# Rotary products on the unscaled rows of q and k, with the norm's factor last, and reordered feed-forward ends

**Profiler page.** One profiled execution on the slowest core, in us unless ns is written; L12 is line 12 of the kernel. 1 busy time (PEld: TensorE's weight loads), 2 busy tenths in 40 slices (PEclk: granted clock), 3 DMA queues, 4 the chain that ended last, 5 costly groups with the idle time before them and its releaser, 6 DMA issues.

```text
span 773.6 us, 15013 instructions; the slowest of 8 cores (766.5 to 773.6 us)
## 1 busy us (share of the span) xinstructions
PE 705.0 (91%) x5252; PEld 591.7 (76%) x5252; DVE 539.3 (70%) x1657; ACT 441.6 (57%) x1009; POOL 418.8 (54%) x471
## 2 busy tenths in 40 slices
PE   7798898978889999999998988999899999999987
PEld 6466686866778877887876766889778988887865
DVE  3978765749746776876769888664976567767645
ACT  1545783534756545765654556855487445666572
POOL 3766662519534656766505756535853237776520
PEclk9979999989999999999999999999999999999999
DMA  6940203022202067985200002000400124865300
GB/s 148 246 125 1 83 1 83 1 70 74 82 1 78 1 147 162 235 214 120 54 0 28 2 0 83 2 1 13 131 2 21 37 76 104 200 146 123 82 4 27
DMA packets 72386, 58.16 MB, mean 75 GB/s; under 512 B 7400, under 2 KB 70264, under 8 KB 72312
## 3 DMA queue, kind: packets, MB, share of 16 engines
q1 hardware_dynamic: 72312, 57.21, 29.3%
HBM read 49.59 MB, written 7.61 MB: 74 GB/s over the span
## 4 chain that ended last, share of the span: by engine, by line
PE 29%; DVE 12%; issue 6%; ACT 5%; POOL 3%; POOLq 0%; DVEq 0%; ACTq 0%
PE bank L1127 10%; PE bank L1140 2%; PE bank L597 2%; ACT e_cols L1270 2%; PE bank L566 2%; PE bank L978 1%; PE bank L1103 1%; PE bank L1064 1%; DVE h_cols L1947 1%; PE bank L1131 1%; PE bank L881 1%; DVE mx L1814 1%; PE bank L727 1%; PE bank L600 1%; PE bank L905 1%
## 5 line engine op out<-in xcount | busy, mean ns | idle before, releaser
L1127 PE MATMUL bank<-qk_cols,o_cols 128*128 128x129 f32 x1024 | 129.0, 278 | 4.6 <-DVE mx L2148 3.6
L1127 PEld LDWEIGHTS bank<-qk_cols,o_cols 128*128 128x128 f32 x1024 | 119.8, 191 | 10.2 <-issue 4.8
L2339 POOL TENSOR_TENSOR o_cols<-h_cols 128x256 f32<-128x256 f32 x128 | 77.4, 625 | 76.5 <-PE bank L1131 53.0
L1270 ACT ACTIVATE e_cols<-e_cols,mx 128x256 f32<-128x256 f32 (+1 forms) x256 | 107.9, 481 | 10.9 <-DVE mx L1926 9.5
L1276 ACT COPY e_cols<-bank 128x512 f32<-128x512 f32 (+1 forms) x144 | 83.6, 581 | 49.3 <-PE bank L1140 16.9
L2319 POOL TENSOR_TENSOR h_parts<-h_cols,o_parts 128x256 fp32r<-128x256 f32 x48 | 36.3, 764 | 69.7 <-ACT o_parts L1423 69.5
L2140 DVE TENSOR_TENSOR e_cols<-bank,third 128x512 f32<-128x512 f32 x64 | 44.2, 690 | 41.1 <-ACT third L1510 41.1
L2301 POOL TENSOR_TENSOR h_cols<-h_cols,rotl 128x512 f32<-128x512 f32 x32 | 55.7, 1741 | 30.3 <-DVE h_cols L1947 30.3
L485 POOL TENSOR_TENSOR o_cols<-h_cols 128x512 f32<-128x512 f32 x62 | 71.2, 1148 | 0.0
L2252 POOL TENSOR_TENSOR low_w<-raw_w,high_w 128x1408 fp32r<-128x1408 f32 (+1 forms) x16 | 40.3, 2519 | 31.2 <-ACT high_w L1245 31.2
L2239 POOL TENSOR_TENSOR rstd<-rstd,half 128x2 f32<-128x2 f32 x20 | 14.0, 702 | 77.5 <-DVE rstd L1748 77.5
(11 more groups left out here) (293 smaller groups left out, 1897.3 us busy)
## 6 DMA issues: line engine op xcount, KB each, us to landing
qk_cols<-tap_rows SPq DMA_DIRECT2D x64, 260.0 KB, 3.7
raw_qkv<-in_L_ffn_wqkv SPq DMA_DIRECT2D x8, 768.0 KB, 6.4
raw_w<-in_w1p SPq DMA_DIRECT2D x32, 176.0 KB, 5.3
key_parts<-qk_parts SPq DMA_DIRECT2D x16, 256.0 KB, 5.7
qk_parts<-query_parts SPq DMA_DIRECT2D x26, 128.0 KB, 3.2
qk_parts<-key_parts SPq DMA_DIRECT2D x26, 128.0 KB, 3.8
raw_w<-in_w2p SPq DMA_DIRECT2D x24, 128.0 KB, 4.2
raw_wo<-in_L_ffn_wo SPq DMA_DIRECT2D x16, 128.0 KB, 3.2
```

The costliest lines, as they stand in the source:

```text
L1127: last = mm(b[:, lo:lo + P + 1], S4[:, (u + 1) % DR, n, jt, :], band[:, (u + 1) % BR, n, jt:jt + P + 1][:, ::-1], start=j == 0 and jt == 0 ...
L1270: last = f(e, e, ACT.Exp, bias=mx[:, u % ER, g:g + 1], scale=sign)
L2339: last = g.tensor_tensor(S4[:, u % DR, n], after, middle, op)
```

**Timings so far.**

| | us |
|---|---|
| median of 3 runs | 772.58 (771.98 to 777.47) |
| the profiled execution, its own time | 775.37 |
| its span on the slowest core (5) | 773.6 |
| spans of the 8 cores | 766.5 to 773.6 |
| PE busy | 705.0 (91%) |
| DVE busy | 539.3 (70%) |
| ACT busy | 441.6 (57%) |
| POOL busy | 418.8 (54%) |

**Task.**

```python
h = shift_token(x)
qkv = h @ wqkv
q, k, v = jnp.split(qkv, 3, axis=-1)
...
q = l2norm(q) * qs          # l2norm(t) = t / clip(norm(t), 1e-12), over each head's 64 values
k = l2norm(k) * ksc
q, k = rotary_xpos(q, k)    # q * cos * scale + rotate_half(q) * sin * scale; k with 1 / scale
o = local_attention(q, k, v)
x = x + o @ wo
h = shift_token(x)
h = (h - mu) / jnp.sqrt(var + 1e-05) * lg + lb
a, g = jnp.split(h @ w1 + b1, 2, axis=-1)
x = x + (a * jax.nn.gelu(g, approximate=False)) @ w2 + b2
```

**Modification.** In the rotary stage ACT now copies q or k from PSUM into `qn` unscaled, ahead of the square. POOL multiplies this copy by the sines, DVE multiplies the row in PSUM by the cosines, they are summed as before, and then DVE multiplies the sum in place in `qa` by the reciprocal of the norm. `rr` has four places instead of two. Three orders change at the ends of the feed-forwards: the load of ACT's exponential table and DVE's normalisation stand behind the last column group, PE's `context_first` stands in the next layer's token products, and the context's turned columns are copied half before and half after `layer_out(1)`, while PE's second half of them stands behind `second_layer`. Two semaphores are merged into `conv_set`.

```diff
--- before.py
+++ after.py
@@ -261,7 +261,7 @@
         rz = sb("rz", [P, 2 * H])
         sq = carve(h_cols, 0, [P, 2, INNER])
         ss = sb("ss", [P, 2, H2])
-        rr = sb("rr", [P, 2, H2])
+        rr = sb("rr", [P, 4, H2])
         qn = carve(h_cols, 2 * INNER, [P, 2, INNER])
         qa = carve(o_cols, 0, [P, 4, INNER])
         qb = carve(h_cols, 4 * INNER, [P, 2, INNER])
@@ -455,7 +455,7 @@
         q3_high, q3_low, pair_ready = signal("q3_high", 2 * NB), signal("q3_low", 2 * NB), signal("pair_ready", TURNED)
         pair_in = [signal(f"pair_in{i}", len([p for p in range(TURNED, len(CONV) // 2) if p % 2 == i]), 32) for i in range(2)]
         parts_out = signal("parts_out", NB, 96)
-        select_set = sem("select_set")
+        sum_ready = signal("sum_ready", DEPTH * NT * 2)
         v3_ready, ones3_ready = signal("v3_ready", NT), signal("ones3_ready")
         s0_ready = signal("s0_ready", len(CONV))
         zt_ready = signal("zt_ready", 2 * NB)
@@ -841,11 +841,13 @@
                             last.then_inc(full_of((k, l, t)), 1)
 
                     def tokens_of(i, t):
-                        reader = (v2_ready, l * NT + t) if i == 2 else (qn_ready, l * 2 * NT + 2 * t + i)
+                        reader = (v2_ready, l * NT + t) if i == 2 else (qa_ready, l * 2 * NT + 2 * t + i)
                         qkv_tokens((("q2", "k2", "v2")[i], l, t), reader, i * INNER)
 
                     tokens_of(0, 0)
                     tokens_of(1, 0)
+                    if s == 0 and l == 1:
+                        context_first()
                     to_features(2 + 2 * l, y, 1, ring=1)
                     tokens_of(0, 1)
                     tokens_of(1, 1)
@@ -1023,11 +1025,10 @@
 
                     if l < DEPTH - 1:
                         to_features(4 + 2 * l, y, 0)
-                        second_layer(1, (lambda: contexts_turned(0), lambda: contexts_turned(1)))
+                        second_layer(1, (lambda: contexts_turned(0), lambda: None))
+                        contexts_turned(1)
                     else:
                         second_layer(1, (lambda: to_features(6, xn, 0), first_heads))
-                    if s == 0 and l == 0:
-                        context_first()
 
 
                 def pair_parts(first, ring=2):
@@ -1067,8 +1068,7 @@
                                 last.then_inc(full_of(("s3", n)), 1)
 
                 if s == 0:
-                    pe.wait_ge(conv_set, 3)
-                    pe.wait_ge(select_set, 1)
+                    pe.wait_ge(conv_set, 4)
                 pair_parts(0)
                 pair_parts(2)
                 values(0)
@@ -1333,6 +1333,9 @@
                         key = (("q2", "k2")[i], l, t)
                         act.wait_ge(full_of(key), full_at(key, it))
                         if t >= 1:
+                            act.wait_ge(qb_ready, due(qb_ready, it, l * 2 * NT + n - 2))
+                        copy(qn[:, i, :], bank_of(key)[:, :]).then_inc(qn_ready, 1)
+                        if t >= 1:
                             act.wait_ge(ss_sum, due(ss_sum, it, l * 2 * NT + n - 2))
                         f(sq[:, i, :], bank_of(key)[:, :], ACT.Square).then_inc(sq_ready, 1)
 
@@ -1340,9 +1343,7 @@
 
                         t, i = divmod(n, 2)
                         act.wait_ge(ss_sum, due(ss_sum, it, l * 2 * NT + n))
-                        if t >= 1:
-                            act.wait_ge(qn_ready, due(qn_ready, it, l * 2 * NT + n - 2))
-                        f(rr[:, i, :], ss[:, i, :], ACT.Sqrt).then_inc(nrm_ready, 1)
+                        f(rr[:, n % 4, :], ss[:, i, :], ACT.Sqrt).then_inc(nrm_ready, 1)
 
                     def local_values(t):
 
@@ -1435,17 +1436,17 @@
                                 f(omr[:, i, :], W[f"L1_ffn_mu_{m}"][:], ACT.Copy, scale=-1.0, bias=1.0).then_inc(omr_set, 1)
                         if n == 3:
                             act.wait_ge(group_in["kg"], 16 * len(loads["kg"]))
-                            copy(select, W["select"][:]).then_inc(select_set, 1)
+                            copy(select, W["select"][:]).then_inc(conv_set, 1)
 
                     for bb in range(NB):
                         for j in range(HF + 1):
                             gates(j, bb)
-                            if l == DEPTH - 1 and bb == 1 and j == HF:
-                                ahead(ACT.Exp)
                             if s == 0 and l == 1 and (bb, j) in ((0, 2), (0, 3), (0, 4), (1, 0)):
                                 conv_constants((bb * 5 + j) - 2)
                             if j >= 1:
                                 hidden_high(j - 1, bb)
+                            if l == DEPTH - 1 and bb == 1 and j == HF:
+                                ahead(ACT.Exp)
                             if (bb, j) in QKV_TIMES and nth(s, l) + 1 < UNROLL * DEPTH:
                                 weight_high(QKV_PIECES[QKV_TIMES.index((bb, j))], "qkv", nth(s, l) + 1, qkv_high)
                             if s == 0 and l == 1 and bb == 1 and j == 1:
@@ -1934,22 +1935,16 @@
                             t, i = divmod(r + 2, 2)
                             dve.wait_ge(sq_ready, due(sq_ready, it, base + r + 2))
                             v.tensor_reduce(ss[:, i, :], sq[:, i, :].rearrange("p (h d) -> p h d", h=H2), AX_X, ALU.add).then_inc(ss_sum, 1)
-                        if 0 <= r + 1 < 2 * NT:
-                            t, i = divmod(r + 1, 2)
                             b = bank_of((("q2", "k2")[i], l, t))
                             dve.wait_ge(full_of((("q2", "k2")[i], l, t)), full_at((("q2", "k2")[i], l, t), it))
-                            dve.wait_ge(nrm_ready, due(nrm_ready, it, base + r + 1))
-                            v.reciprocal(rr[:, i, :], rr[:, i, :]).then_inc(rr_ready, 1)
-                            dve.wait_ge(rr_ready, own(rr_ready, it))
-                            q4 = qn[:, i, :].rearrange("p (h d) -> p h d", h=H2)
-                            if r + 1 >= 2:
-                                dve.wait_ge(qb_ready, due(qb_ready, it, base + r - 1))
-                            stt(q4, wide(rr[:, i, :], [P, H2, HD2], 2), 1e12, b[:, :].rearrange("p (h d) -> p h d", h=H2), ALU.min, ALU.mult).then_inc(qn_ready, 1)
-                            dve.wait_ge(qn_ready, own(qn_ready, it))
+                            dve.wait_ge(qn_ready, due(qn_ready, it, base + r + 2))
                             if t >= 2:
                                 dve.wait_ge(full_of((("qT", "kT")[i], l, t - 2)), full_at((("qT", "kT")[i], l, t - 2), it))
-                            q3 = qa[:, (r + 1) % 4, :].rearrange("p (h d) -> p h d", h=H2)
-                            tt(q3, q4, wide(rotl[:, l, t % 2, 2 * i, :], [P, H2, HD2], 1), ALU.mult).then_inc(qa_ready, 1)
+                            q3 = qa[:, (r + 2) % 4, :].rearrange("p (h d) -> p h d", h=H2)
+                            tt(q3, b[:, :].rearrange("p (h d) -> p h d", h=H2), wide(rotl[:, l, t % 2, 2 * i, :], [P, H2, HD2], 1), ALU.mult).then_inc(qa_ready, 1)
+                        if 0 <= r + 1 < 2 * NT:
+                            dve.wait_ge(nrm_ready, due(nrm_ready, it, base + r + 1))
+                            v.reciprocal(rr[:, (r + 1) % 4, :], rr[:, (r + 1) % 4, :]).then_inc(rr_ready, 1)
                         if r == -1:
                             features_low(2 + 2 * l, 1)
 
@@ -1957,7 +1952,12 @@
                             i = r % 2
                             dve.wait_ge(qb_ready, due(qb_ready, it, base + r))
                             dve.wait_ge(qa_ready, due(qa_ready, it, base + r))
-                            tt(qa[:, r % 4, :], qa[:, r % 4, :], qb[:, i, :], ALU.add).then_inc((qr_ready, kr_ready)[i], 1)
+                            tt(qa[:, r % 4, :], qa[:, r % 4, :], qb[:, i, :], ALU.add).then_inc(sum_ready, 1)
+                        if r >= 0:
+                            dve.wait_ge(rr_ready, due(rr_ready, it, base + r))
+                            dve.wait_ge(sum_ready, due(sum_ready, it, base + r))
+                            q3 = qa[:, r % 4, :].rearrange("p (h d) -> p h d", h=H2)
+                            stt(q3, wide(rr[:, r % 4, :], [P, H2, HD2], 2), 1e12, q3, ALU.min, ALU.mult).then_inc((qr_ready, kr_ready)[r % 2], 1)
                         if r >= 2 * NT - 3:
                             local_softmax(r - (2 * NT - 3))
                         if s == 0 and l == 1 and r == 1:
@@ -2065,17 +2065,19 @@
                             taps_turned()
                         if j == 2 and l == DEPTH - 1:
                             moments(4, 0, halves_of(x))
-                        if j == 4 and l == DEPTH - 1:
+                        if j == HF and l == DEPTH - 1:
                             normalised(4, 0, whole_of(x), xn)
                         if s == 0 and l == 0 and j == 0:
                             context_scaled(0)
                         if s == 0 and l == 0 and j == 2:
```

(20 more changed lines are left out.)

**Effect.** The edit saved 0.99% of the run time.

The changed kernel takes 766.99 us (median of 6 runs, 765.95 to 769.11) against 774.45 us (6 runs, 771.98 to 777.47) of the kernel before, whose first three runs gave the 772.58 above. The ratio is 0.9901, 95% interval [0.988, 0.9922]: 7.5 us faster. The profiled execution spans 757.8 to 765.4 us on the eight cores. Every ratio leaves out the runs in which one die ran at a lower clock and took longer, three of 20 of the kernel before beside the experiments and one of ten of the orders alone. Beside the experiments the kernel before has a median of 774.90 us; a gain in us given with a ratio is worked out from the ratio.

What follows compares the result with a forecast made beforehand. The prediction took POOL's queue to bound the rotary work, DVE close behind. Rotary 8 us, feed-forward ends 2.6 and context work 1 sum to 11.6 us; three quarters, 9 us, were taken: 764 us, range 755 to 773.

Steps and rivals of the forecast that it cites:

- POOL is the bound and starts 3.0 us earlier: Rotary stretch: POOL's queue is full from its first sine product, which could start near 541.1 instead of 544.11.
- DVE's cosine product gets cheaper by what the norm's product gets dearer: Rotary tiles: cosine product from 1.56 to about 0.7 us on PSUM, norm's product up from 0.69 by as much.
- POOL's time for a tile stays: Rotary stretch: POOL does the same work per tile, which stood at 3.08 us a tile.
- 0.7 to 1.5 us given back at the end: End of each layer's rotary work: the norm's factor now follows the sum, costing 0.7 to 1.5 us.
- Net about 2 us for a layer, 8 us in four: Rotary part: the earlier start less the cost at the end gains about 2 us a layer, four times.
- 1.3 us in each of two steps at the feed-forward's end: Feed-forward's end: the later table load frees ACT's last casts, for which PE waits; 2.6 us in all.
- 1 us for the reordered context work: Context work, done once: its new order may give 1 us.
- A quarter taken off the sum of 11.6 us: Whole sum: three quarters taken, 9 us, since DVE and the stage behind may absorb some.
- The copies stay off the path: Rotary stage: ACT's 32 further copies, 19 us, were expected not to lengthen the path.
- The way to the other side: Rotary tiles: DVE waits and dearer SBUF products add 0.5 us per tile, about 780 us; slower by over 1%: chance 0.10.

Runs made afterwards that it cites:

- the orders alone: The kernel before with the new orders (table load, normalisation, context pieces) and its old rotary code: 773.41 us, ratio 0.9966 to the kernel before.
- the rotary part alone: The changed kernel with every order put back and only the new rotary code kept: 768.25 us, ratio 0.9897 to the kernel before.

**Why the prediction was right.**

The forecast was 764 us, 8.6 us faster than 772.58; measured were 766.99 us, 7.5 us faster than the 774.45 of the kernel before in six runs, ratio 0.9901. The main cause of the outcome is POOL's earlier start in each layer's rotary stretch: it begins 2.9 to 3.0 us earlier behind the layer's first token matmul in three layers and 2.4 us in the fourth. With the first product held back by one wait the kernel took 778.86 us, so more than the whole gain was lost; that wait also holds up ACT's third copy and leaves DVE behind at the end, so the run doesn't give the worth of the start alone. The rotary part alone took 768.25 us, ratio 0.9897 [0.9858, 0.9936]; in its trace the earlier starts of the four layers are 11.3 us, shorter passes of POOL add 3.3, and the longer ends take 6.8 away, which leaves 7.8 us. The reordered ends with the moved context work, alone, took 773.41 us, 0.9966 [0.9943, 0.9989]. The mechanism was right. That the sum came so close is in part luck, since several sizes missed to either side.

- POOL is the bound and starts 3.0 us earlier: right. The first sine product moved from 5.22 to 2.26 us behind the first token matmul in the last layer. Not foreseen was that the early product holds up DVE's normalisation in the first layer of each step: its two operations take 1.67 us instead of 0.74, PE waits 0.9 us longer for them, and POOL then stands idle for 1.81 us.
- DVE's cosine product gets cheaper by what the norm's product gets dearer: right in direction, mis-sized. The cosine product fell by 0.88 us, from 1.56 to 0.68, but the factor rose by 0.25, from 0.69 to 0.94 in the median, where as much as the fall was expected. The rest shows on POOL, whose add rose from 1.28 to 1.61 us while its sine product fell from 1.74 to 1.29. The forecast counted five DVE operations for a tile; there are four (reduction, reciprocal, two products), and a fifth, the sum, only for the last two.
- POOL's time for a tile stays: right in the main. The last layer's settled pace is 2.92 to 2.94 us a tile where it was 3.04 to 3.08, and over the first seven products it is 3.02 against 3.06. POOL's last two products stand 1.35 us apart instead of 2.41, as neither waits for DVE. How tight this trade is showed the kernel with both products on SBUF: 3.35 us a tile and 786.69 us, so the move of the cosine product to PSUM is what allows the norm's factor to move to SBUF, without being the gain itself.
- 0.7 to 1.5 us given back at the end: too small. From the end of the last sine product to the last k it went from 2.00 to 3.95 us in the last layer and from 2.00 to 3.60 in two others, so 1.6 to 1.95 us. The sum and the factor are one behind the other on DVE, for q and then for k, and the local softmax's operations stand between.
- Net about 2 us for a layer, 8 us in four: 1.56, 1.57 and 2.70 us in the three layers that can be compared (in the fourth the moved context products stand in the measured stretch), 7.8 us for four with the rotary part alone. The tail's larger price was made good by a shorter pass of POOL's in the second layer of each step, 1.4 to 1.5 us, which the forecast didn't have: luck.
- 1.3 us in each of two steps at the feed-forward's end: mis-sized. It was 0.95 us in the last step and 0.54 us in the first, with the orders alone. The wait of 1.62 us shrank to 0.23, but the last cast is still behind the table load, and PE now waits 0.22 us for the normalisation, which was moved behind the last column group as well.
- 1 us for the reordered context work: 1.0 us with the orders alone, but beside the rotary part the same stretch was 1.7 us longer with the moved work than without it. The cores of a run differ by as much, so this stays open.
- A quarter taken off the sum of 11.6 us, for what DVE and the stage behind may absorb: right in its size by luck. The stage behind absorbed nothing, as the gain at the last k arrives whole at the first gate of the feed-forward; what is missing is in the reordered ends and the context work.
- The copies stay off the path: right, with one remark. POOL's next product no longer waits for DVE, but DVE's reduction now waits for the square, which stands behind the copy, which waits for POOL's product two tiles back. DVE, busy 23.6 of 31 us there, has the time for it.
- The way to the other side, DVE held up by POOL's sums and by its own dearer SBUF products until the time is about 780 us, did not come about: in the last layer's stretch (core 5) DVE shows no idle time that a sum of POOL's ended, and 4.5 us that ACT's square ended, and its SBUF product grew less than the PSUM one shrank.

**What to carry to other kernels.**

Where an engine's queue is full from its first instruction to its last, look at what stands ahead of the first one: a linear factor that needs a reduction can be applied behind the product, and the queue then starts on the raw data. The price is at the other end, where the factor becomes the last step, and it is paid in full for the last tile; count sum and factor of the last tiles one behind the other. Look too at what runs on DVE where the queue now starts: here a normalisation was held up by the first product, and with it PE and the queue itself. Before adding an operation with all operands in SBUF to DVE beside a busy POOL, count it into POOL's time, and move another to PSUM in exchange.

**What the runs showed of the hardware.**

In the rotary stretch, DVE's operations with all operands in SBUF and POOL's operations take turns. In the timeline of after, core 5:

```profile
540.73 0.68 DVE L1944 TENSOR_TENSOR o_cols<-bank,rotl 128x512 f32<-128x512 f32 x1
540.74 1.27 POOL L2301 TENSOR_TENSOR h_cols<-h_cols,rotl 128x512 f32<-128x512 f32 x1
...
541.32 0.19 DVE L1947 RECIPROCAL rr<-rr 128x8 f32<-128x8 f32 x1
...
541.43 1.13 DVE L1960 SCALAR_TENSOR_TENSOR o_cols<-rr,o_cols 128x512 f32<-128x512 f32 x1
...
542.09 1.63 POOL L2305 TENSOR_TENSOR o_cols<-o_cols,h_cols 128x512 f32<-128x512 f32 x1
...
543.68 1.28 POOL L2301 TENSOR_TENSOR h_cols<-h_cols,rotl 128x512 f32<-128x512 f32 x1
...
544.53 0.97 DVE L1960 SCALAR_TENSOR_TENSOR o_cols<-rr,o_cols 128x512 f32<-128x512 f32 x1
...
545.04 1.60 POOL L2305 TENSOR_TENSOR o_cols<-o_cols,h_cols 128x512 f32<-128x512 f32 x1
```

The factor (541.43, 1.13 us) ends at 542.56, 0.55 us behind the end of POOL's sine product (542.01); the next one (544.53, 0.97) ends at 545.50, 0.54 behind POOL's 544.96. It waits for POOL's operation and then runs about 0.55 us. POOL's add that was issued meanwhile (542.09) takes 1.63 instead of 1.28 us: it waits for the factor in its turn. The cosine product from PSUM (540.73) takes 0.68 beside the same POOL operation. So a long duration holds a wait for the other engine. The same in numbers, core 5: before, 23 of the 32 cosine products began while a POOL operation ran, and each ended 0.55 us behind it; the other nine took 0.69 us.

Added up, one tile costs about 1.28 + 1.28 + 0.55 us, 3.1 us, which is an estimate a little above what was measured, as a part can fall between two POOL operations: the last layer's settled pace was 3.04 to 3.08 before and 2.92 to 2.94 after. With a second such product on DVE the sum is 3.7 us and the measured pace 3.35.

An operation with one tile read from SBUF can be held up too: DVE's normalisation, 128x256 from SBUF to SBUF, took 1.35 us where it began 0.07 us behind a POOL product, and 0.41 us in the kernel before and with POOL's first product held back. The Trainium skill, "SBUF — State Buffer", section "Who interferes with whom", says that a DVE instruction with two SBUF inputs contends with a GpSimd instruction that reads SBUF, that one with at most one such input doesn't (outside the two-port modes), and that the ports they share are an exclusive lock that goes to whoever issues first. The trace agrees: 0.68 us for the cosine product beside POOL, and an end 0.55 us behind POOL's for the factor, which takes 0.63 to 0.69 us when nothing is in its way. Whether the normalisation ran in a two-port mode no run here shows.

The table load took 1.28 us. The Trainium skill, "ScalarE: Activation LUTs", section "What ACT_TABLE_LOAD costs", gives about 1283 ns for it, and this case's rows agree. The Trainium skill adds there about 1380 ns of drain for a switch of tables; behind the load at 611.44 the next activation begins at 612.74, 0.02 us after its end, so none stands behind it here.
